# Attention: probabilities times values with 32-column stationaries on four output strips, in one core's MoE tower

## The chip, the cores and the metric

One core of one Trainium2 chip runs the whole kernel. The time is the device time in microseconds of one execution. A core has five engines that run side by side and meet at semaphores: PE (TensorE, matrix products; its weight loads are listed apart as PEld), ACT (ScalarE), DVE (VectorE), POOL (GpSimd) and SP (which here issues DMAs).

## The reference

The program is two transformer blocks over 16 batches of 128 tokens, width 256. Block 0: token merging by a strided convolution with a layer norm, windowed attention (window 64, 16 heads of 16), a mixture of 16 experts with a shared MLP. Block 1: causal attention, a mixture of 64 experts. The change lies in both attentions, whose core is

```python
scores = jnp.einsum('bqhd,bkhd->bhqk', qc, k) / scale
scores = jnp.where(causal[None, None], scores, NEG_INF)
attn = jax.nn.softmax(scores, axis=-1)
out_c = jnp.einsum('bhqk,bkhd->bqhd', attn, v).reshape(B, CHUNK, H * D)
```

and, in block 0, the same with each query limited to the 64 keys up to its own.

## The kernel before

The sequence after merging is 128 tokens, so one batch is one tile of 128 queries by 128 keys for each of 16 heads. Two batches form a pair; there are 8 pairs in each block (`pairs`). All numbers are float32. The work of a pair is spread over two turns of a loop. Every turn has two **steps**: the first computes the scores of batch 0 of pair i and finishes batch 1 of pair i - 1, the second computes the scores of batch 1 of pair i and finishes batch 0 of pair i. So 32 steps finish a batch, 16 in each block; the last of each block (pair 7, batch 1) has no scores beside it.

A step goes over four groups of four heads, b = 0 to 3 (`step`; head(b, j) = 8 (j // 2) + 2 b + j % 2). On PE, for each b:

- `scores` (L816): two products of 32 rows by 128 columns, moving 256 columns, into a score bank;
- `turn_probs` (L826): four transposes of the exponentials of the batch being finished, into one of two turn banks (waits for the copy of group b - 2 out of that bank);
- `values` of group b - 1 (L841): four products, whose stationary is a 128x128 slice of `v_wide`. That tile holds the 16 value columns of each head with 128 zero columns behind them, so a slice of 128 columns has one head's values in the place of that head and zeros elsewhere. All 16 heads thus add into the same 128 output partitions of `mix_bank`. The last group's values come after the loop.

ACT has the same four groups in its own `step`: `keep_turned` (L1196) copies a turn bank into `probsT`, then `exponentials` (L1187) takes four heads of the scores that DVE has masked and whose maximum it has taken (`greatest`, L1442). DVE puts its normalisations, layer norms and the routing between its four `greatest`. The order on each engine is written out by hand; semaphores tie the engines (`turned`, `pv_done`, `exp_done`, `max_done`, `mix_done`).

Between the steps PE runs full-width products: after the first step in block 0 `turn_inverse` (L869), `turn_x` (L766), `spread_inverse` (L876), `conv` (L775) and `project_out` (L886); after the second step `turn_normed` (L783), which waits for a layer norm through DVE and POOL, `route` (L902) and the projections (L794, L802). In block 1 the projections of q and k stand between `spread_inverse` and `project_out`, and after the second step come only `route` and `project_v`. `keep_v` (L1177) copies the new values into `v_wide` and waits for all values of the pair before.

Of the kernel before, what the change touches and what calls it, by code (L numbers as in the profile page):

```python
# [24 lines left out]
ACT = mybir.ActivationFunctionType  # L25
AX = mybir.AxisListType

P = 128
D = 256
DC = D // P  # L30
HEADS = 16
HD = D // HEADS
# [5 lines left out]
SBANKS = HEADS // HEADS_PER_BANK  # L38
# [5 lines left out]
def wait(eng, sem, count):  # L44

    if not isinstance(count, int) or count > 0:
        eng.wait_ge(sem, count)
# [104 lines left out]
def build(nc, a, out):  # L152
    B, TOK, _ = a["x"].shape
    S = TOK // 2
    PAIRS = B // 2
    NE0, _, F0 = a["L0_ffn_w_gate"].shape
    NE1, _, F1 = a["L1_ffn_w1"].shape
    K0, K1 = 2, 3
    N = B * S
# [12 lines left out]
    with ctx:  # L172
        def sb(name, shape, dt=F32):
            return ctx.enter_context(nc.sbuf_tensor(name, shape, dt))

        def sem(name):
            return ctx.enter_context(nc.semaphore(name))
# [10 lines left out]
        score_bank, turn_bank, mix_bank = bank[0:2], bank[2:4], bank[4]  # L188
# [25 lines left out]
        kT = sb("kT", [P, DC, 2, 2, P])  # L214


        HALF = (P // HD) * (P + HD)
        v_wide = sb("v_wide", [P, 2 * DC, HALF])
        probsT = sb("probsT", [P, SBANKS, BANK])
        neg_max = sb("neg_max", [P, 2, HEADS])  # L220
        exp_sum = sb("exp_sum", [P, 2, HEADS])
# [111 lines left out]
        const_p, const_d, prep_full, prep_free = sem("const_p"), sem("const_d"), sem("prep_full"), sem("prep_free")  # L333

        layers = []
        for n in range(2):
            L = Layer(sem, n)
# [36 lines left out]
        def front(L, i, k):  # L374

            return k % 2, i * (L.NF // 2) + k // 2
# [6 lines left out]
        def head(b, j):  # L383

            return 8 * (j // 2) + 2 * b + j % 2
# [342 lines left out]
        def _(pe):  # L728
# [77 lines left out]
            def scores(L, i, t, b):  # L806
                if t == 0 and b == 0:

                    for k in (1, 2):
                        fb, n = front(L, i, L.KF + k)  # L810
                        wait(pe, L.front_free[fb], n + 1)

                wait(pe, L.max_done, 8 * i + 4 * t + b - 1)
                row = 32 * b
                for m in range(DC):
                    last = pe.matmul(score_bank[b % 2][:, 2 * m * P:2 * (m + 1) * P], qT[row:row + 32, m, t, :],  # L816
                                     kT[row:row + 32, m, t, :, :], start=True, stop=True)
                last.then_inc(L.score_full, 1)

            def turn_probs(L, i, t, b):  # L820
                n = 8 * i + 4 * t + b

                wait(pe, L.exp_done, n + 1)
                wait(pe, L.turned, n - 1)
                for j in range(HEADS_PER_BANK):
                    last = pe.transpose(turn_bank[b % 2][:, j * P:(j + 1) * P], probs[:, t, head(b, j), :], ident[:, :])  # L826
                last.then_inc(L.turn_full, 1)

            def values(L, i, t, b):


                wait(pe, L.turned, 8 * i + 4 * t + b + 1)
                if b == 0:

                    fb, fn = front(L, i, L.KF + 3)
                    wait(pe, L.front_free[fb], fn + 1)
                    wait(pe, L.mix_done, i)
                for j in range(HEADS_PER_BANK):
                    m, own = divmod(head(b, j), P // HD)
                    col = (2 * m + t) * P  # L840
                    last = pe.matmul(mix_bank[:, col:col + P], v_wide[:, DC * t + m, own * P:(own + 1) * P],  # L841
                                     probsT[:, b, j * P:(j + 1) * P], start=b == 0 and j == 0,
                                     stop=b == SBANKS - 1 and j % 2 == 1, skip_group_check=True)
                last.then_inc(L.pv_done, 1)

            def step(L, s, a, beside):


                for b in range(SBANKS):
                    if s:  # L850
                        scores(L, *s, b)
                    if a:
                        turn_probs(L, *a, b)
                        if b >= 1:
                            values(L, *a, b - 1)
                    beside(b)
                if a:
                    values(L, *a, SBANKS - 1)

            def back_job(L, i, k):  # L860

# [54 lines left out]
            def pairs(L):  # L916
                def body(i):
# [9 lines left out]
                    def beside_second(b):  # L927
                        if b == SBANKS - 1 and before_:
                            turn_ffn_in(L, i - 1)

                    step(L, (i, 0) if now else None, (i - 1, 1) if before_ else None, beside_first)
                    if before_:
                        turn_inverse(L, i - 1)
# [13 lines left out]
                    if now:  # L947
                        step(L, (i, 1), (i, 0), beside_second)
                    else:
                        beside_second(SBANKS - 1)  # L950
# [185 lines left out]
        def _(act):  # L1136
            def from_front(L, i, k):

                b, n = front(L, i, k)
                wait(act, L.front_full[b], n + 1)  # L1140
                return front_bank[b], L.front_free[b]
# [30 lines left out]

            def keep_v(L, i):

                wait(act, L.pv_done, 8 * i)
                bk, free = from_front(L, i, L.KF + 3)
                act.activation(v_wide[:, :, :].rearrange("p g (j n) -> p g j n", n=P + HD)[:, :, :, 0:HD],  # L1177
                               bk[:, :].rearrange("p (g j d) -> p g j d", g=2 * DC, d=HD), ACT.Copy).then_inc(free, 1)

            def exponentials(L, i, t, b):  # L1180
                if b == 0:
# [9 lines left out]
            def keep_turned(L, i, t, b):  # L1191
                n = 8 * i + 4 * t + b

                wait(act, L.turn_full, n + 1)
                wait(act, L.pv_done, n - 3)
                act.activation(probsT[:, b, :], turn_bank[b % 2][:, :], ACT.Copy).then_inc(L.turned, 1)  # L1196

            def step(L, s, a, beside):

                for b in range(SBANKS):  # L1200
                    if a:
                        keep_turned(L, *a, b)
                    beside(b)
                    if s:
                        exponentials(L, *s, b)
# [29 lines left out]
            def pairs(L):  # L1235
                def body(i):
# [14 lines left out]
                    if now and L is L0:  # L1251
                        keep_v(L0, i)
# [6 lines left out]
                    if now and L is L1:  # L1259
                        keep_v(L1, i)  # L1260
# [89 lines left out]
        def _(dve):  # L1350
# [8 lines left out]
            keep_weights(0, 2)  # L1359


            dve.memset(v_wide[:, :, :], 0.0).then_inc(const_d, 1)
            dve.memset(ones_b[:, :], 1.0)
            dve.wait_ge(const_p, 19)
            dve.tensor_scalar(row_id[:, 1:2], row_id[:, 0:1], HD.bit_length() - 1, 1, ALU.logical_shift_right,
# [86 lines left out]

            def normalise(L, i):

                wait(dve, L.pv_done, 8 * i + 8)

                wait(dve, L.back_free, i * L.NB + 2)
                dve.tensor_tensor(mixedT[:, :, :], mix_bank[:, :].rearrange("p (c n) -> p c n", c=DC),
                                  inv_rows[:, :, :], ALU.mult).then_inc(L.mix_done, 1)
# [118 lines left out]
            def pairs(L):  # L1578
                def body(i):
# [24 lines left out]
                    if before_:  # L1604
                        normalise(L, i - 1)
# [204 lines left out]
```

## Time and profile before

| | |
|---|---|
| median of 3 runs | 1480.03 us (1472.63 to 1480.41) |
| profiled execution | 1485.31 us, span 1483.5 us, mean granted clock 0.936 |
| PE busy | 1346.4 us, 91% |
| ACT busy | 565.6 us, 38% |
| DVE busy | 537.7 us, 36% |
| POOL busy | 360.4 us, 24% |
| L841, values: PE | 139.7 us, 1024 records, mean 282 ns |
| attention of block 0 / block 1 in the span | about 33 to 321 us / 672 to 921 us |

Busy is the time in which an engine has an instruction running; records of PE overlap, and a float32 product has two records. The granted clock is the share of TensorE's full clock that was let through: 1.00 is 2.4 GHz, 0.50 is 1.2 GHz. The profiled execution is one run; the median of the others is 5.3 us below it.

### The profile page before, as it was taken

The page shows a single profiled execution, that of the slowest core. Times are in us where ns is not written, and L with a number is a line of the kernel's source. Part 1 is how long each engine was busy: PE and PEld are TensorE (multiplying, and loading weights), DVE is VectorE, ACT ScalarE, POOL GpSimd, SP SyncE. Part 2 cuts the span into 40 slices and gives each one's busy share as a digit, 9 for nine tenths or more (in the row PEclk, how much of TensorE's full clock was granted, in tenths as well). Part 3 has the DMA queues.
Part 4 walks back from the last instruction along what each step waited for, and adds up shares of the span by engine and source line. Part 5 has one row for each costly group of instructions (what it writes and reads, how often), then busy time and mean ns, then how long its engine had stood idle before and what let it go on. Part 6 is the DMA issues. An engine that isn't in the chain of part 4 may idle for free.

```text
span 1483.5 us, 25790 instructions
## 1 busy us (share of the span) xinstructions
PE 1346.4 (91%) x7680; PEld 1102.3 (74%) x7680; DVE 537.7 (36%) x2675; ACT 565.6 (38%) x1960; POOL 360.4 (24%) x343
## 2 busy tenths in 40 slices
PE   6899999987798898879999997499999999999996
PEld 4677777764677777557787775388888888888885
DVE  4355555542244343333556554211212212112120
ACT  1666665641122122035766663123223232232231
POOL 2123333221044434400222213112112122121121
PEclk8899999987898889999999899599999999999998
DMA  9700000000255555351000001289998899999992
GB/s 335 278 15 30 29 29 29 15 22 28 85 134 104 139 120 118 64 195 62 22 16 9 8 7 46 70 263 300 288 303 290 288 307 286 295 299 286 305 289 73
DMA packets 148815, 218.04 MB, mean 147 GB/s; under 512 B 9603, under 2 KB 117093, under 8 KB 148736
## 3 DMA queue, kind: packets, MB, share of 16 engines
q1 hardware_dynamic: 129824, 197.18, 39.0%
q0 software_dynamic: 18944, 20.28, 8.1%
q8 instruction: 23, 0.38, 0.1%
q14 instruction: 24, 0.20, 0.0%
HBM read 178.51 MB, written 45.19 MB: 151 GB/s over the span
## 4 chain that ended last, share of the span: by engine, by line
PE 76%; DVE 6%; issue 6%; DMA 4%; ACT 4%; POOL 2%; SPq 0%; POOLq 0%; DVEq 0%; ACTq 0%
PE bank L1103 16%; PE bank L1116 15%; PE bank L816 8%; PE bank L841 5%; PE bank L794 4%; PE bank L826 4%; PE bank L1043 4%; PE bank L997 3%; PE bank L1118 3%; ACT probs L1187 2%; PE bank L886 2%; PE bank L775 2%; DMA stream<-arena,slot_token 2%; PE bank L1089 2%; PE bank L1007 1%
## 5 line engine op out<-in xcount | busy, mean ns | idle before, releaser
L1342 ACT ACTIVATE dhidT<-bank,b1T 128x128 f32<-128x128 f32 x512 | 145.9, 368 | 357.4 <-PE bank L1103 357.4
L1103 PE MATMUL bank<-probsT,arena 128*128 128x128 f32 x2048 | 241.7, 277 | 0.0
L1103 PEld LDWEIGHTS bank<-probsT,arena 128*128 128x128 f32 x2048 | 236.0, 194 | 0.6 <-issue 0.3
L1116 PE MATMUL bank<-arena,dhidT 128*128 128x256 f32 x1024 | 231.7, 379 | 0.0
L1116 PEld LDWEIGHTS bank<-arena,dhidT 128*128 128x128 f32 x1024 | 189.7, 190 | 23.5 <-issue 0.3
L719 POOL DMA_INDIRECT stream<-probsT,slot_token x64 | 98.9, 1545 | 424.4 <-DMA stream<-probsT,slot_token 371.4
L1187 ACT ACTIVATE probs<-probs,neg_max 128x128 f32<-128x128 f32 x512 | 198.0, 390 | 10.4 <-DVE neg_max L1442 10.1
L1771 DVE TENSOR_SCALAR probsT<-bank,slot_gate 128x256 f32<-128x256 f32 x64 | 30.9, 484 | 407.1 <-PE bank L1118 400.7
L1442 DVE CUSTOM_DVE_ANT_0 probs<-bank,mask 128x128 f32<-128x128 f32 x512 | 117.3, 285 | 124.1 <-PE bank L816 122.5
L816 PE MATMUL bank<-kT,qT 32*128 32x256 f32 x512 | 145.4, 409 | 4.5 <-DVE neg_max L1442 2.1
L633 POOL DMA_INDIRECT rows<-ffn_in,scatter_i x80 | 79.9, 999 | 257.8 <-DVE scatter_i L1564 208.9
L841 PE MATMUL bank<-probsT,v_wide 128*128 128x128 f32 x1024 | 139.7, 282 | 1.5 <-ACT probsT L1196 1.3
L1196 ACT ACTIVATE probsT<-bank 128x512 f32<-128x512 f32 x128 | 75.1, 589 | 154.1 <-PE bank L826 153.6
L841 PEld LDWEIGHTS bank<-probsT,v_wide 128*128 128x128 f32 x1024 | 128.5, 197 | 2.2 <-ACT probsT L1196 2.1
L816 PEld LDWEIGHTS bank<-kT,qT 32*128 32x128 f32 x512 | 86.2, 190 | 38.5 <-issue 20.4
L1187 ACT ACTIVATION_READ_ACCUMULATOR probs<-probs,neg_max 128x1 f32 x512 | 97.2, 190 | 0.0
L1055 PE MATMUL bank<-arena 128*128 128x256 f32 (+3 forms) x288 | 71.8, 398 | 18.8 <-DVE arena L1713 18.8
L690 POOL DMA_INDIRECT stream<-arena,slot_token x48 | 72.9, 1518 | 63.8 <-DVE arena L1713 51.9
L826 PEld LDWEIGHTS bank<-ident,probs 128*128 128x128 f32 x512 | 55.3, 144 | 40.8 <-issue 36.5
L826 PE MATMUL bank<-ident,probs 128*128 128x128 f32 x512 | 85.5, 291 | 0.0
L1318 ACT ACTIVATE arena<-bank 128x320 f32<-128x320 f32 (+1 forms) x48 | 20.9, 436 | 165.8 <-PE bank L1043 165.8
L1055 PEld LDWEIGHTS bank<-arena 128*128 128x128 f32 (+3 forms) x288 | 48.6, 176 | 35.6 <-DVE arena L1713 22.1
(171 smaller groups left out, 1750.5 us busy)
## 6 DMA issues: line engine op xcount, KB each, us to landing
arena<-L_ffn_w SPq DMA_DIRECT2D x128, 1024.0 KB, 7.2
rows<-zeros SPq DMA_DIRECT2D x13, 1024.0 KB, 13.1
drows<-rows SPq DMA_DIRECT2D x64, 132.0 KB, 7.6
arena<-L_ffn_w_gate SPq DMA_DIRECT2D x16, 352.0 KB, 3.8
arena<-L_ffn_w_up SPq DMA_DIRECT2D x16, 352.0 KB, 4.4
early<-rows SPq DMA_DIRECT2D x16, 264.0 KB, 2.7
early<-x SPq DMA_DIRECT2D x8, 512.0 KB, 3.8
arena<-L_ffn_w_down SPq DMA_DIRECT2D x16, 256.0 KB, 3.2
```

Of the source, the lines that this page charges most:

```text
L633: g.indirect_dma_start(L.rows, bass.IndirectOffsetOnAxis(ap=scatter_i[:, k, t:t + 1], axis=0), ffn_in[:, t, :], None, bounds_check=L.E * L ...
L719: g.indirect_dma_start(stream, bass.IndirectOffsetOnAxis(ap=slot_token[:, u, 0:1], axis=0), dy[:, u % 2, :], None, bounds_check=N + NCT * ...
L816: last = pe.matmul(score_bank[b % 2][:, 2 * m * P:2 * (m + 1) * P], qT[row:row + 32, m, t, :], kT[row:row + 32, m, t, :, :], start=True, s ...
L826: last = pe.transpose(turn_bank[b % 2][:, j * P:(j + 1) * P], probs[:, t, head(b, j), :], ident[:, :])
L841: last = pe.matmul(mix_bank[:, col:col + P], v_wide[:, DC * t + m, own * P:(own + 1) * P], probsT[:, b, j * P:(j + 1) * P], start=b == 0 a ...
L1055: mm = pe.matmul(bank[6 + (NCT * u + s) % 2][0:m, 0:D], hidT[u][0:fm, j, r:r + m], down_w[u][0:fm, j, :], start=j == 0, stop=j == NFT - 1)
L1103: mm = pe.matmul(bank[2 + 2 * (u % 2) + half][:, jj * P:(jj + 1) * P], w1_sb[u][:, c, j * P:(j + 1) * P], drowsT[:, u % 2, c, :], start=c ...
L1116: pe.matmul(bank[6 + u % 2][:, 0:D], dhidT[:, u % 2, j, :], w2_sb[u][:, j, :], start=j == 0, stop=False)
L1187: last = act.activation(probs[:, t, hd, :], probs[:, t, hd, :], ACT.Exp, scale=-1.0, bias=neg_max[:, t, hd:hd + 1], accum_out=exp_sum[:, t ...
L1196: act.activation(probsT[:, b, :], turn_bank[b % 2][:, :], ACT.Copy).then_inc(L.turned, 1)
L1342: last_ = act.activation(dhidT[:, u % 2, j, :], bank[2 + 2 * (u % 2) + half][:, jj * P:(jj + 1) * P], ACT.Gelu, bias=b1T[:, j, bass.ds(e, 1)])
L1442: last = dve.tensor_tensor_reduce(probs[:, t, hd, :], score_bank[b % 2][:, j * P:(j + 1) * P], L.mask[:, :], -1.0, 3e38, ALU.add, ALU.min, ...
```

## The change

- `v_wide` (4 x 1152 columns) becomes `v_pad` (4 x 8 x 32 columns): 32 columns per head, its 16 value columns in the left or the right half and zeros in the other half.
- A product of `values` has a 32-column stationary and writes 32 of the 128 output partitions, strip b for group b. The two heads of a strip add into it. The number of products is as before, 16 for each batch.
- `values` runs once for each batch, after all four groups of `turn_probs`, and takes the four strips in turn for each j. It therefore waits for the fourth copy of ACT.
- `pv_done` counts 2 a pair instead of 8, and what waits for it is adapted; the first group's copy of the next batch still waits for all values of the last.
- `keep_v` writes the same 512 elements a partition in another pattern, and the memset at the start covers 1024 columns instead of 4608.

```diff
--- before.py
+++ after.py
@@ -214,8 +214,8 @@
         kT = sb("kT", [P, DC, 2, 2, P])
 
 
-        HALF = (P // HD) * (P + HD)
-        v_wide = sb("v_wide", [P, 2 * DC, HALF])
+        STRIP = 2 * HD
+        v_pad = sb("v_pad", [P, 2 * DC, (P // HD) * STRIP])
         probsT = sb("probsT", [P, SBANKS, BANK])
         neg_max = sb("neg_max", [P, 2, HEADS])
         exp_sum = sb("exp_sum", [P, 2, HEADS])
@@ -826,21 +826,21 @@
                     last = pe.transpose(turn_bank[b % 2][:, j * P:(j + 1) * P], probs[:, t, head(b, j), :], ident[:, :])
                 last.then_inc(L.turn_full, 1)
 
-            def values(L, i, t, b):
-
-
-                wait(pe, L.turned, 8 * i + 4 * t + b + 1)
-                if b == 0:
-
-                    fb, fn = front(L, i, L.KF + 3)
-                    wait(pe, L.front_free[fb], fn + 1)
-                    wait(pe, L.mix_done, i)
+            def values(L, i, t):
+
+
+                wait(pe, L.turned, 8 * i + 4 * t + SBANKS)
+                fb, fn = front(L, i, L.KF + 3)
+                wait(pe, L.front_free[fb], fn + 1)
+                wait(pe, L.mix_done, i)
                 for j in range(HEADS_PER_BANK):
-                    m, own = divmod(head(b, j), P // HD)
+                    m, r = divmod(j, 2)
                     col = (2 * m + t) * P
-                    last = pe.matmul(mix_bank[:, col:col + P], v_wide[:, DC * t + m, own * P:(own + 1) * P],
-                                     probsT[:, b, j * P:(j + 1) * P], start=b == 0 and j == 0,
-                                     stop=b == SBANKS - 1 and j % 2 == 1, skip_group_check=True)
+                    for b in range(SBANKS):
+                        own = 2 * b + r
+                        last = pe.matmul(mix_bank[b * STRIP:(b + 1) * STRIP, col:col + P],
+                                         v_pad[:, DC * t + m, own * STRIP:(own + 1) * STRIP], probsT[:, b, j * P:(j + 1) * P],
+                                         start=j == 0, stop=r == 1, skip_group_check=True)
                 last.then_inc(L.pv_done, 1)
 
             def step(L, s, a, beside):
@@ -851,11 +851,9 @@
                         scores(L, *s, b)
                     if a:
                         turn_probs(L, *a, b)
-                        if b >= 1:
-                            values(L, *a, b - 1)
                     beside(b)
                 if a:
-                    values(L, *a, SBANKS - 1)
+                    values(L, *a)
 
             def back_job(L, i, k):
 
@@ -1172,10 +1170,10 @@
 
             def keep_v(L, i):
 
-                wait(act, L.pv_done, 8 * i)
+                wait(act, L.pv_done, 2 * i)
                 bk, free = from_front(L, i, L.KF + 3)
-                act.activation(v_wide[:, :, :].rearrange("p g (j n) -> p g j n", n=P + HD)[:, :, :, 0:HD],
-                               bk[:, :].rearrange("p (g j d) -> p g j d", g=2 * DC, d=HD), ACT.Copy).then_inc(free, 1)
+                act.activation(v_pad[:, :, :].rearrange("p g (s a d) -> p (g s) a d", a=4, d=HD)[:, :, 0:4:3, :],
+                               bk[:, :].rearrange("p (g r d) -> p g r d", r=2, d=HD), ACT.Copy).then_inc(free, 1)
 
             def exponentials(L, i, t, b):
                 if b == 0:
@@ -1192,7 +1190,7 @@
                 n = 8 * i + 4 * t + b
 
                 wait(act, L.turn_full, n + 1)
-                wait(act, L.pv_done, n - 3)
+                wait(act, L.pv_done, 2 * i + t)
                 act.activation(probsT[:, b, :], turn_bank[b % 2][:, :], ACT.Copy).then_inc(L.turned, 1)
 
             def step(L, s, a, beside):
@@ -1359,7 +1357,7 @@
             keep_weights(0, 2)
 
 
-            dve.memset(v_wide[:, :, :], 0.0).then_inc(const_d, 1)
+            dve.memset(v_pad[:, :, :], 0.0).then_inc(const_d, 1)
             dve.memset(ones_b[:, :], 1.0)
             dve.wait_ge(const_p, 19)
             dve.tensor_scalar(row_id[:, 1:2], row_id[:, 0:1], HD.bit_length() - 1, 1, ALU.logical_shift_right,
@@ -1452,7 +1450,7 @@
 
             def normalise(L, i):
 
-                wait(dve, L.pv_done, 8 * i + 8)
+                wait(dve, L.pv_done, 2 * i + 2)
 
                 wait(dve, L.back_free, i * L.NB + 2)
                 dve.tensor_tensor(mixedT[:, :, :], mix_bank[:, :].rearrange("p (c n) -> p c n", c=DC),
```

PE in the first step of block 0 for which both halves exist (scores of pair 1, batch 0; values of pair 0, batch 1), from the third group on. `bank2` and `bank3` are the turn banks, `bank4` is `mix_bank`; square brackets give the semaphores waited for. Before:

```order
L816 MATMUL bank0<-kT,qT 128x256 [waits max_done_0]
L826 MATMUL bank2<-ident,probs 128x128 [waits turned_0,exp_done_0]
L841 MATMUL bank4<-probsT,v_wide 128x128 [waits turned_0]
L816 MATMUL bank1<-kT,qT 128x256 [waits max_done_0]
L826 MATMUL bank3<-ident,probs 128x128 [waits turned_0,exp_done_0]
L841 MATMUL bank4<-probsT,v_wide 128x128 [waits turned_0]
L869 MATMUL bank7<-ident,exp_inv 16x128 [waits inv_done_0]
```

The same stretch in the changed program:

```order
L816 MATMUL bank0<-kT,qT 128x256 [waits max_done_0]
L826 MATMUL bank2<-ident,probs 128x128 [waits turned_0,exp_done_0]
L816 MATMUL bank1<-kT,qT 128x256 [waits max_done_0]
L826 MATMUL bank3<-ident,probs 128x128 [waits turned_0,exp_done_0]
L841 MATMUL bank4<-probsT,v_pad 32x128 [waits front_free_01,turned_0]
L841 MATMUL bank4<-probsT,v_pad 32x128 x15
L867 MATMUL bank7<-ident,exp_inv 16x128 [waits inv_done_0]
```

Each row stands for the first product of its job; the others of a job follow it without a wait. The values of groups 1 to 3 no longer stand between the transposes and the next scores; all sixteen stand behind the last transpose, and behind one wait for `turned`.

## Rows read from the trace of the kernel before

**Rows 1.** Stretches: length, busy of PE, PEld, DVE, ACT, POOL, granted clock, DMA

```profile
139.70:149.93 10.23, 10.23 (x70) 8.22 (x69) 4.46 (x37) 7.90 (x35) 0.00 (x0) 1.00 0.00 0
157.92:170.06 12.14, 10.65 (x70) 8.48 (x69) 10.44 (x51) 9.01 (x37) 7.79 (x10) 1.00 0.00 1
```

**Rows 2.** Timeline of PE, block 0, first step: start, length, work

```profile
139.70 1.13 PE L816 MATMUL bank<-kT,qT 32*128 32x256 f32 x4
141.34 1.12 PE L816 MATMUL bank<-kT,qT 32*128 32x256 f32 x4
...
142.89 1.06 PE L841 MATMUL bank<-probsT,v_wide 128*128 128x128 f32 x8
143.87 1.12 PE L816 MATMUL bank<-kT,qT 32*128 32x256 f32 x4
...
148.95 1.14 PE L841 MATMUL bank<-probsT,v_wide 128*128 128x128 f32 x8
149.93 0.38 PE L869 MATMUL bank<-ident,exp_inv 128*16 128x128 f32 x2
150.15 0.60 PE L766 MATMUL bank<-ident,early 128*128 128x128 f32 x4
```

**Rows 3.** Timeline of ACT, same step

```profile
141.62 0.60 ACT L1196 ACTIVATE probsT<-bank 128x512 f32<-128x512 f32 x1 [2.28 <-PE bank L826]
...
143.65 0.57 ACT L1196 ACTIVATE probsT<-bank 128x512 f32<-128x512 f32 x1
...
148.24 0.60 ACT L1196 ACTIVATE probsT<-bank 128x512 f32<-128x512 f32 x1 [0.41 <-PE bank L826]
```

**Rows 4.** Timeline of PE's weight loads, behind the first scores of that step

```profile
140.75 0.42 PEld L826 LDWEIGHTS bank<-ident,probs 128*128 128x128 f32 x4 [0.33 <-issue]
```

**Rows 5.** Timeline of PE, block 0, end of the second step

```profile
167.51 1.06 PE L841 MATMUL bank<-probsT,v_wide 128*128 128x128 f32 x8
170.06 0.65 PE L783 MATMUL bank<-ident,normed 128*128 128x128 f32 x4 [1.49 <-DVE normed L1389]
```

**Rows 6.** Timeline of PE, block 1, last values of a second and a first step

```profile
776.83 1.06 PE L841 MATMUL bank<-probsT,v_wide 128*128 128x128 f32 x8
...
790.30 1.16 PE L841 MATMUL bank<-probsT,v_wide 128*128 128x128 f32 x8
```

**Rows 7.** Timeline of ACT, the last copy in the same two steps

```profile
775.70 0.60 ACT L1196 ACTIVATE probsT<-bank 128x512 f32<-128x512 f32 x1 [0.33 <-PE bank L826]
...
789.67 0.58 ACT L1196 ACTIVATE probsT<-bank 128x512 f32<-128x512 f32 x1
```

**Rows 8.** Instructions of the tile v_wide: the memset at the start

```profile
L1362 DVE MEMSET v_wide<- x1: 3898/3898/3898, 8.3 to 8.3; 128x4608 f32 x1
```

**Rows 9.** Timeline of PE, block 1, a first step with a slow clock

```profile
812.41 1.12 PE L816 MATMUL bank<-kT,qT 32*128 32x256 f32 x4 [0.35 <-ACT kT L1169]
...
815.59 1.91 PE L841 MATMUL bank<-probsT,v_wide 128*128 128x128 f32 x8
```

**Rows 10.** Stretches with columns as in rows 1: clock before, in falls

```profile
812.41:815.59 3.18, 3.18 (x16) 2.22 (x17) 2.57 (x17) 0.71 (x2) 0.00 (x0) 1.00 0.00 0
815.59:822.19 6.60, 6.60 (x27) 5.31 (x25) 3.11 (x23) 5.17 (x24) 0.92 (x2) 0.50 0.00 0
303.59:313.83 10.24, 10.24 (x31) 7.09 (x30) 3.63 (x22) 3.99 (x17) 2.87 (x4) 0.50 0.08 30
```

**Rows 11.** Timeline of PE, block 0, the fall after two waits

```profile
300.19 1.12 PE L876 MATMUL bank<-exp_invT,own_rows 16*128 16x256 f32 x4 [0.77 <-ACT exp_invT L1212]
302.79 3.04 PE L886 MATMUL bank<-wT,mixedT 128*128 128x256 f32 x8 [1.48 <-DVE mixedT L1458]
...
313.57 1.24 PE L816 MATMUL bank<-kT,qT 32*128 32x256 f32 x4
```

**Rows 12.** Timeline of PE, block 0, the same work at full clock

```profile
156.10 1.89 PE L886 MATMUL bank<-wT,mixedT 128*128 128x256 f32 x8
...
162.09 1.13 PE L816 MATMUL bank<-kT,qT 32*128 32x256 f32 x4
```

## Prediction

> **What bounds the kernel now.** I read the page for the busy shares, then the granted clock by stretches, then the timelines of PE and ACT for whole pairs. PE has the largest share by far, 91%, and in attention it is almost never idle: a first step of block 0 is 10.23 us long and PE is busy for all of it, at the full clock [rows 1]. So PE bounds the steps, and a reader would expect any saving on PE to come out at the end. The timeline of one step says more. A group of scores and transposes takes 1.64 us (139.70 to 141.34), eight records of values 0.98 us (142.89 to 143.87) [rows 2]; four of the first and four of the second are the 10.2 us and some waits for a change of operation. ACT beside it needs 2.03 us for a group, one copy and four exponentials (141.62 to 143.65), and starts with its first copy 1.92 us into the step; its last copy starts 8.54 us in, of which 0.41 us is a wait for PE [rows 3]. ACT could have started it at 141.62 + 3 x 2.03 = 147.71. **PE has only about half a microsecond more to do than ACT in such a step.** In block 1 it has none: in the first step the last copy starts at 789.67 without a wait and the last values at 790.30, 0.63 us later [rows 6, 7]; the second has a wait of 0.33 us before its last copy. And the second step of block 0 ends in a wait of PE: the last values are issued at 167.51, and PE then stands for 1.49 us until DVE's layer norm lets it transpose at 170.06 [rows 5].
>
> **Values as 32-column products.** Sixteen products of two records each are issued for a batch as before. The full array does them at 0.98/8 = 0.12 us a record [rows 2], 3.9 us a step. What 32-column strips take, no row shows. If the strips run in turn, a record of 128 moving columns costs what it does now: 32 x 0.12 = 3.8 us. If all four run side by side it is a quarter, 0.96 us. I take the middle, 16 x 0.12 = 1.9 us, for this reason: a float32 product has two records for the same strip, one behind the other, so that only the second record of one strip and the first of the next are left to run together. Both ends are kept for the range.
>
> **Changing the width.** Behind the scores, which use 32 rows, the weight loads of the next operation stand for 0.33 us [rows 4]. Where the width of the stationary changes (128 columns, then 16 for L869, then 128 again) nothing of the kind is to be seen: eight records of L841 take 0.98 us and the two of L869 0.22 us [rows 2]. I cost the two new changes of a step at nothing. The Trainium skill ("TensorEngine Tiling (Array Packing)", Key Properties) states that changing the tiling mode drains the engine. By that rule two drains of 0.33 us in 32 steps would be 21 us more; the trace agrees for rows and not for columns.
>
> **Values behind the last copy.** Now PE runs the four groups without values in 4 x 1.64 = 6.6 us and then waits for ACT's fourth copy; the first three quarters of the values no longer cover ACT. By step:
> - Block 0, first: the copy starts at 147.71, values 0.63 us later at 148.34, and end at 150.2; before, at 149.93 [rows 2]. +0.3 us.
> - Block 0, second: values started at 167.51 end at 169.4, before 170.06, so the wait for the layer norm hides them. 0.
> - Block 1, first: start as before at 790.30, 1.9 us instead of 0.98. +0.9 us.
> - Block 1, second: copy 0.33 us earlier at 775.37, values from 776.0 to 777.9; before 776.83 + 0.98 = 777.8. +0.1 us.
>
> That is 1.3 us for a pair of each block, 8 pairs: +10 us. The last step of each block has no exponentials: 4 x (0.5 + 0.98) = 5.9 us become 2.0 + 0.6 + 1.9 = 4.5 us (a group of 1.64 us less its scores of 1.12 leaves 0.5 for the transposes [rows 2]), -3 us for both. The memset was 3.90 us for 4608 columns [rows 8] and has 1024 now; PE's convolution covers it nearly to its end, 0. `keep_v` writes as many elements, 0, and it follows the last values as before. **With the clock as it is: +7 us.**
>
> **The clock.** This is the largest term. The granted clock went from 1.00 to 0.50 within attention only at certain places. One is a first step of block 1: behind a wait of 0.35 us PE ran scores, transposes, scores, transposes from 812.41 to 815.59 at 1.00, no full-width product among them, and then 6.60 us at 0.50 [rows 9, 10]. The other is the end of block 0's pairs: waits of 0.77 and 1.48 us with only short products between, then 10.24 us at 0.50 [rows 10, 11]. Where the same scores and transposes came directly behind full-width products (L886 at 156.10), the clock stayed at 1.00, and also over the wait of 1.49 us in rows 5, which has full-width values on its near side [rows 1, 5]. The changed step has only scores and transposes for 6.6 us, then PE waits for ACT for 2.0 us (148.34 less 139.70 + 6.6), then come products that fill a quarter of the width. That is worse than each place where the clock fell, and it is in every step. I expect **a fall in each of the 32 steps**, ended by the full-width products between the steps.
>
> Price of one: from L886 at 302.79 to the scores at 313.57, 10.78 us; the same work at full clock, 156.10 to 162.09, 5.99 us: 4.8 us [rows 11, 12]. This is the nearest, since it too begins with PE waiting and needs full-width work to end. Low end: 6.60 us at half clock, 3.3 us lost. High end: it also lasts through the 6.2 us from 149.93 to 156.10 [rows 2, 12], half of it on average, 4.8 + 3.1 = 7.9 us. In the second steps of block 0 the wait of 1.49 us takes up as much of it. 32 x 4.8 - 8 x 1.5 = **+142 us** (+94 to +241).
>
> **Sum:** 7 + 142 = +149 us on the profiled execution's 1485.3 us; that is 5.3 us above the median shown, so against the median 1480.0 + 149 = **1629 us**, with 1581 to 1728 from the price of a fall.
>
> **Rivals.**
> - *The strips run in turn and the clock falls.* 3.8 us for 1.9: 24 steps x 1.9 = 46 us, 8 x 1.3 us where the wait no longer hides it (167.51 + 3.8 against 170.06), 4 us in the last steps: +60. Half of the extra work at half clock is 30 more. 1629 + 90 = 1719 us. For it: no row shows two strips at once. Chance 0.10.
> - *The strips run in turn, the clock holds.* 1480 + 7 + 60 = 1547 us. Against: longer values on a quarter of the width do nothing for the clock. 0.08.
> - *The clock holds, two records at a time.* 1487 us, which is at the edge of 0.5%, about what a measurement of this kernel can tell from no change. 0.10.
> - *Faster: four strips side by side, clock held.* Place: the end of each step; price: values in 0.96 us. Block 0 first steps 148.34 + 0.96 = 149.3, -0.6; block 1 first 0; block 1 second 776.0 + 0.96 = 777.0, -0.8: -11 us, and -5 us in the last two: 1464 us. It decides if the sixteen products take under some 1.3 us and the clock is at 1.00 through the steps; more than this cannot be gained, since ACT's last copy starts where it does. 0.10. The Trainium skill ("TensorE: Matmul & The Clock Gate", Part 3, Measured speedup vs the span model) gives 2.38 times for three column strips of 512 columns. By that factor alone 3.8 us become 1.6 us, and with the clock held the time is about 1480 us; no run here shows it yet.
>
> **How the numbers follow.** The forecast has 0.62; with the first rival, 0.72 for a clock that falls. Faster 0.10 (the last rival). The third rival lies at the edge, so 0.07 of its 0.10 is no change and 0.03 slower: slower 0.62 + 0.10 + 0.08 + 0.03 = 0.83. The range leaves out the fastest case and the upper part of the first: 1486 to 1730 us.
>
> **What the profile after would show.** Right: granted clock at 0.50 in each pair, its mean over the attention stretches near 0.75, PE idle for 2 to 3 us before L841 released by ACT's L1194 (the former L1196), 32 records of L841 in about 1.9 us where the clock is 1.00, ACT's groups still 2.03 us apart. Wrong: a clock of 1.00 through the steps (then 1464 to 1547 us by the length of L841), values that take 3.8 us (strips in turn) or about 1 us, or ACT's last copy earlier than 8 us after a step's start, which would mean that ACT did not bound it.

## Result and profile after

| | before | changed |
|---|---|---|
| median | 1480.22 us (1472.63 to 1484.3, 4 runs) | 1536.11 us (1534.16 to 1539.0, 4 runs) |
| span of the profiled execution | 1483.5 us | 1534.6 us |
| mean granted clock | 0.936 | 0.871 |
| L841, busy of PE | 139.7 us | 49.0 us |

The ratio is 1.0376, with a 95% interval of 1.0341 to 1.0412: 56 us slower. The forecast was 1629 us, so the sign was right and the size too large by 93 us.

The page of the changed kernel: busy shares, then the shares of the chain that ended last, then the group of the values (busy, mean ns of one | idle before it, what ended it).

```profile
PE 1350.3 (88%) x7680; PEld 1066.2 (69%) x7680; DVE 525.8 (34%) x2675; ACT 562.8 (37%) x1960; POOL 360.8 (24%) x343
...
PE 66%; ACT 10%; DVE 8%; issue 7%; DMA 4%; POOL 3%; SPq 0%; DVEq 0%; POOLq 0%; ACTq 0%
...
L841 PE MATMUL bank<-probsT,v_pad 128*32 128x128 f32 x1024 | 49.0, 351 | 52.2 <-ACT probsT L1194 52.2
```

The values lost 91 us of busy time, and in front of them stand 52.2 us of waiting for ACT, in place of 1.5 us. Yet PE's total is as large as before (1346.4 us): other work took up what was saved. The stretches of both attentions show by what. Before:

```profile
33.00:328.70 295.70, 277.42 (x1601) 222.46 (x1600) 159.60 (x941) 178.27 (x661) 78.64 (x94) 0.96 0.16 60
657.20:916.20 259.00, 247.10 (x1433) 197.21 (x1432) 135.96 (x857) 166.83 (x641) 48.75 (x64) 0.95 0.10 34
```

And changed (columns as in [rows 1]: length, busy of five engines, granted clock, DMA):

```profile
31.80:369.50 337.70, 290.82 (x1600) 214.96 (x1600) 155.01 (x941) 178.25 (x661) 79.39 (x94) 0.77 0.15 54
694.10:970.00 275.90, 241.78 (x1432) 172.47 (x1432) 135.54 (x857) 164.05 (x641) 48.95 (x65) 0.79 0.09 32
```

The attentions are 42.0 and 16.9 us longer; the rest of the program differs by under 8 us. A granted clock of 0.77 over 337.7 us is 2 x 0.23 x 337.7 = 155 us at 1.2 GHz; the four rows give 24 and 26 us before, 155 and 116 us changed. A stretch at 1.2 GHz is called a fall below: the two attentions have 8 of them before and 25 after.

PE's timeline of the changed kernel in block 0: the end of a second step, and the first step behind it.

```profile
139.61 1.08 PE L841 MATMUL bank<-probsT,v_pad 128*32 128x128 f32 x32 [1.95 <-ACT probsT L1194]
142.29 1.11 PE L783 MATMUL bank<-ident,normed 128*128 128x128 f32 x4 [1.60 <-DVE normed L1387]
...
144.76 5.61 PE L794 MATMUL bank<-normedT,wT 128*128 128x256 f32 x16
...
152.03 1.13 PE L816 MATMUL bank<-kT,qT 32*128 32x256 f32 x4
...
160.86 1.08 PE L841 MATMUL bank<-probsT,v_pad 128*32 128x128 f32 x32 [2.10 <-ACT probsT L1194]
161.87 0.39 PE L867 MATMUL bank<-ident,exp_inv 128*16 128x128 f32 x2
162.09 1.75 PE L766 MATMUL bank<-ident,early 128*128 128x128 f32 x8
163.78 2.07 PE L874 MATMUL bank<-exp_invT,own_rows 16*128 16x256 f32 x4
165.78 5.36 PE L775 MATMUL bank<-conv_wT,early 128*128 128x256 f32 x16
170.97 1.89 PE L884 MATMUL bank<-wT,mixedT 128*128 128x256 f32 x8
172.79 1.13 PE L816 MATMUL bank<-kT,qT 32*128 32x256 f32 x4
```

All 32 records of values take 1.01 us (160.86 to 161.87). They start 8.83 us into the step (160.86 less 152.03). ACT's timeline of that step shows why: the last copy starts 8.00 us into it (forecast: 8.01), and the copies are 2.02 us apart.

```profile
153.97 0.60 ACT L1194 ACTIVATE probsT<-bank 128x512 f32<-128x512 f32 x1 [2.29 <-PE bank L826]
...
158.01 0.58 ACT L1194 ACTIVATE probsT<-bank 128x512 f32<-128x512 f32 x1
160.03 0.59 ACT L1194 ACTIVATE probsT<-bank 128x512 f32<-128x512 f32 x1
```

The step itself runs at 1.00; then the clock falls behind the wait, in the full-width work between the steps. The stretches of that timeline:

```profile
143.19:152.03 8.84, 8.84 (x34) 7.41 (x33) 3.64 (x24) 3.21 (x6) 0.00 (x0) 0.69 0.00 0
152.03:162.09 10.06, 7.96 (x71) 5.58 (x71) 5.29 (x44) 8.12 (x37) 0.06 (x1) 1.00 0.00 0
162.09:171.00 8.91, 8.91 (x31) 6.70 (x30) 1.11 (x2) 2.63 (x6) 3.95 (x4) 0.62 0.34 120
```

### The profile page after: what moved, and what is told of

Its sections match the earlier page's. It is cut to its first block, busy times and chain, and to the rows that moved or that the text cites. A ratio compares the mean times of both kernels' runs of the same rounds, so it can differ in the third digit from the quotient of the medians.

```text
span 1534.6 us, 25800 instructions
## 1 busy us (share of the span) xinstructions
PE 1350.3 (88%) x7680; PEld 1066.2 (69%) x7680; DVE 525.8 (34%) x2675; ACT 562.8 (37%) x1960; POOL 360.8 (24%) x343
## 4 chain that ended last, share of the span: by engine, by line
PE 66%; ACT 10%; DVE 8%; issue 7%; DMA 4%; POOL 3%; SPq 0%; DVEq 0%; POOLq 0%; ACTq 0%
PE bank L1101 15%; PE bank L1114 14%; ACT probs L1185 7%; PE bank L794 6%; PE bank L1041 3%; PE bank L995 3%; PE bank L841 3%; PE bank L1116 3%; PE bank L816 3%; PE bank L775 2%; PE bank L884 2%; ACT probsT L1194 2%; PE bank L874 2%; DMA stream<-arena,slot_token 2%; PE bank L1087 2%
## 5 line engine op out<-in xcount | busy, mean ns | idle before, releaser
L816 PE MATMUL bank<-kT,qT 32*128 32x256 f32 x512 | 152.3, 424 | 2.8 <-DVE neg_max L1440 2.3
L841 PE MATMUL bank<-probsT,v_pad 128*32 128x128 f32 x1024 | 49.0, 351 | 52.2 <-ACT probsT L1194 52.2
L826 PE MATMUL bank<-ident,probs 128*128 128x128 f32 x512 | 92.5, 310 | 0.0
L826 PEld LDWEIGHTS bank<-ident,probs 128*128 128x128 f32 x512 | 60.6, 154 | 43.9 <-issue 31.0
L607 POOL TENSOR_SCALAR var_eps<-moments 128x2 f32<-128x2 f32 x40 | 8.8, 221 | 297.3 <-DVE moments L1380 297.3
L841 PEld LDWEIGHTS bank<-probsT,v_pad 128*32 128x32 f32 x1024 | 36.4, 139 | 59.3 <-ACT probsT L1194 39.1
```

What stands on the lines that cost most here:

```text
L841: last = pe.matmul(mix_bank[b * STRIP:(b + 1) * STRIP, col:col + P], v_pad[:, DC * t + m, own * STRIP:(own + 1) * STRIP], probsT[:, b, j * ...
```

## The experiments

Ten kernels, each compared with runs of the kernel before on the same chip. Two theories of the clock stand against each other at first: it is let go by the wait for ACT at the end of every step (the order), or by products of a quarter of the width. Later ones ask how much of the loss the clock is, and what the strips bring without it. The letters in the expectations are each run's own. Where a kernel has extra products, they are of full width and write columns of `mix_bank` (or of a front bank) that are overwritten before they are read.

**The order alone** (`e1_order`). Full-width stationaries as before, but all values behind the fourth copy:

```diff
-                        if b >= 1:
-                            values(L, *a, b - 1)
                     beside(b)
                 if a:
-                    values(L, *a, SBANKS - 1)
+                    for b in range(SBANKS):
+                        values(L, *a, b)
```

> The change's order with the old width: full 128-column stationaries, all sixteen products of a batch behind ACT's fourth copy. Theory A (narrow products on top of the wait lower the clock; the order alone costs only the lost cover): the values end 2.3, 1.3, 2.9 and 2.1 us later in the four kinds of step, 8.6 us a pair of each block, so 1480 + 69 = about 1550 us, and since 3.9 us of full-width work closes every step the clock falls in fewer than 15 of the 32 steps. Theory B (PE's wait alone makes the clock fall, whatever the width): as many falls as in the changed kernel (25 in attention), so 1550 + 60 = about 1610 us.

Measured: 1571.53 us (1567.79 to 1578.9), ratio 1.0621 (1.0546 to 1.0697). The clock fell 26 times, without a single product of values of a quarter of the width, for 2 x (0.15 x 353.2 + 0.09 x 298.3) = 160 us:

```profile
32.00:385.20 353.20, 315.09 (x1601) 254.68 (x1600) 155.23 (x941) 177.88 (x661) 82.40 (x97) 0.85 0.14 52
711.20:1009.50 298.30, 256.96 (x1433) 204.11 (x1432) 135.23 (x857) 163.65 (x641) 52.09 (x68) 0.91 0.09 30
```

The number of falls is that of the higher expectation, the time lies between the two. So the wait, behind scores and transposes alone, is enough to make it fall. The falls are shorter than the changed kernel's (160 us for 271): here they run out in the full-width values, as PE's timeline shows, 6.58 us (165.72 to 172.30) where 3.6 are needed at full clock, and L766 behind them is at full clock again.

```profile
165.72 6.74 PE L841 MATMUL bank<-probsT,v_wide 128*128 128x128 f32 x32 [2.10 <-ACT probsT L1195]
172.30 0.38 PE L868 MATMUL bank<-ident,exp_inv 128*16 128x128 f32 x2
172.52 1.37 PE L766 MATMUL bank<-ident,early 128*128 128x128 f32 x8
```

**The width alone** (`e2_width`). The changed kernel's strips and `v_pad`, but the values of a group behind its own copy, as before:

```diff
-            def values(L, i, t):
+            def values(L, i, t, b):
...
-                wait(pe, L.turned, 8 * i + 4 * t + SBANKS)
+                wait(pe, L.turned, 8 * i + 4 * t + b + 1)
...
-                    for b in range(SBANKS):
```

> The change's width with the old order: 32-column strips, each group's four products one group after its transposes, so no wait for ACT at the end of a step, but one strip at a time. Four products take 8 x 0.107 = 0.86 us for 0.98. Theory A: no full-width product is left within a step, so the clock falls in most steps although PE does not wait; about 1540 us, 1500 to 1600. Theory B: PE does not wait, so no more falls than before, and 1465 to 1480 us.

Measured: 1488.85 us (1482.34 to 1494.83), ratio 1.0052 (1.0021 to 1.0084), with 5 falls and as long at 1.2 GHz as the kernel before, 51 us. Narrow products without the wait do not cost the clock. Nor do the strips gain, for products in one strip follow each other as slowly as full-width ones; eight of them take 0.99 us (143.22 to 144.21), as in [rows 2]. And something is lost in front of them: from the transposes to the values it is 0.59 us here and 0.50 in the kernel before, which waits for the same copy there. Four groups make some 0.4 us a step. That is what the steps at full clock show, from their first scores to the next step's: 18.58 us for 18.22 (block 0, first), 18.19 for 17.80 and 14.13 for 13.68 (block 1), and only in the second steps of block 0, which end in the wait for a layer norm, 18.74 for 18.86. Over eight pairs this makes some 8 us. Here, then the transposes of the kernel before, whose values follow at 142.89 [rows 2]:

```profile
142.63 0.66 PE L826 MATMUL bank<-ident,probs 128*128 128x128 f32 x4
143.22 1.06 PE L842 MATMUL bank<-probsT,v_pad 128*32 128x128 f32 x8
144.21 1.13 PE L816 MATMUL bank<-kT,qT 32*128 32x256 f32 x4
```

```profile
142.39 0.66 PE L826 MATMUL bank<-ident,probs 128*128 128x128 f32 x4
```

**The four strips one after another** (`e5_serial`). The changed kernel with the loops over j and b exchanged, so that the eight records of a strip come together:

```diff
-                for j in range(HEADS_PER_BANK):
-                    m, r = divmod(j, 2)
-                    col = (2 * m + t) * P
-                    for b in range(SBANKS):
+                for b in range(SBANKS):
+                    for j in range(HEADS_PER_BANK):
+                        m, r = divmod(j, 2)
+                        col = (2 * m + t) * P
```

> The changed kernel with the strips one after the other instead of in turn: eight records to one strip, then the next. If the 1.01 us for 32 records in the changed kernel comes from the four strips running side by side, neighbours must be of different strips, and the values now take 32 x 0.107 = 3.4 us at full clock: 2.4 us more in 24 steps, some 5 us where the wait for the layer norm hides them no longer, 1536 + 60 = about 1595 us if the clock falls as in the changed kernel. If the clock counts PE's running time and not the width of its products, its falls get shorter, as with the full-width values in the same order (160 us at 1.2 GHz in attention for 271), and the time is 1555 to 1570 us. If products overlap whatever their strip, it stays at 1536 us.

Measured: 1535.58 us (1531.37 to 1540.67), ratio 1.0368 (1.0304 to 1.0432), the same as the changed kernel. The total says "overlap whatever the order"; the timeline says something else. The values of the first step take 4.39 us here (153.99 to 158.38), all of it at a granted clock of 0.50, and L841 has 116.5 us of busy time for 49.0:

```profile
153.99 4.46 PE L841 MATMUL bank<-probsT,v_pad 128*32 128x128 f32 x32 [2.10 <-ACT probsT L1194]
158.38 0.60 PE L867 MATMUL bank<-ident,exp_inv 128*16 128x128 f32 x2
158.77 1.46 PE L766 MATMUL bank<-ident,early 128*128 128x128 f32 x8
160.16 1.13 PE L874 MATMUL bank<-exp_invT,own_rows 16*128 16x256 f32 x4
```

Where the clock is at 1.00 they take 2.39 us (776.15 to 778.54), more than the 1.01 us of strips in turn and less than the 3.4 us expected:

```profile
776.15 2.46 PE L841 MATMUL bank<-probsT,v_pad 128*32 128x128 f32 x32 [1.66 <-ACT probsT L1194]
778.54 1.10 PE L900 MATMUL bank<-router,ffn_inT 128*128 128x64 f32 x8
```

The single records of these values show how. Within a strip they start one at a time, 0.11 us apart, but the first record of the next strip (776.616) starts with the fifth of the one before (776.610). So the second half of one strip runs beside the first half of the next. The overlap depends on the order, but it does not need immediate neighbours of different strips.

What the longer values cost, shorter falls give back: L874 and what follows are at full clock, and the time at 1.2 GHz is 170 us for 271, with 28 falls. By my estimate from these numbers, 1.4 us more for each of 32 batches is 44 us, and 101 us less at half clock is worth up to 50: two differences that cancel. A total alone would have misled here.

**The wait filled** (`e3_fill`, `e4_spread`). Eight extra products a batch stand where PE would wait; in the first all eight right ahead of the values, in the second two behind each group's transposes:

```diff
+                    if a and s and b < SBANKS - 1:
+                        fill(L, *a, 2)
                 if a:
+                    if s:
+                        fill(L, *a, 2)
                     values(L, *a)
```

> The changed kernel with eight 128x128 products of weights in each step between the last transposes and the values, 1.8 us at full clock, into columns of the mix bank that the values overwrite; they add nothing to the result and take the place of PE's wait of 2 us. Theory A (the clock is the whole loss): far fewer falls, mean clock of the attention above 0.9, and 1465 to 1490 us, at or under the kernel before. Theory C (the loss is the wait for ACT itself): 1536 us or a little more.

> As the run with eight filling products, but two behind each of the four groups of transposes. Theory A: 1465 to 1490 us, with no more falls than with all eight together. Theory C: 1536 us or more, and up to 1560 where the filling delays the scores for DVE and ACT.

Measured: 1484.41 us (1480.49 to 1496.63), ratio 1.005 (1.001 to 1.0089), and 1475.25 us (1466.59 to 1487.88), ratio 0.9979 (0.9938 to 1.002). Work added that computes nothing makes the changed kernel 52 and 61 us faster. The wait before L841 went from 52.2 to 7.7 and 12.4 us. In the first, the clock over the attentions:

```profile
33.30:331.60 298.30, 274.88 (x1840) 210.61 (x1840) 155.12 (x941) 177.12 (x661) 79.26 (x94) 0.92 0.16 60
653.20:915.20 262.00, 244.96 (x1672) 185.00 (x1672) 135.34 (x857) 164.16 (x641) 48.76 (x64) 0.90 0.10 33
```

**All waits filled** (`e6_fill_waits`). As `e4_spread`, with seven products more before `turn_normed`, eight before each of the last two `project_out` of a block and four before the last batch's values:

> The run with filling products behind each group of transposes, and such products also in the other waits of the attention: seven before the transposes that wait for block 0's layer norm, eight before the output projection of each block's last two turns, four before the last batch's values. Theory A: block 0's remaining falls (64 us at 1.2 GHz) go, for 1450 to 1465 us, under the kernel before. Rival: what is left there is hidden in those waits, and the time stays at 1475 us.

```diff
                     if next_ and L is L0:
+                        if now:
+                            fill_mix(L0, i, 1, 7)
                         turn_normed(L0, i + 1)
...
                     if before_:
+                        if not next_:
+                            fill(L, front_bank[0][:, 0:P], 8)
                         project_out(L, i - 1)
```

Measured: 1462.46 us (1458.92 to 1466.18), ratio 0.9876 (0.983 to 0.9922): 18 us faster than the kernel before, and 2 us from the 1464 us of the rival "faster". Four falls are left. Stretches, and a first step (L849 is the extra product, L898 what was L884):

```profile
31.40:318.60 287.20, 274.81 (x1962) 217.01 (x1962) 158.41 (x941) 177.50 (x661) 78.80 (x95) 0.98 0.18 65
647.40:895.30 247.90, 230.55 (x1696) 178.23 (x1696) 136.31 (x857) 165.27 (x641) 49.02 (x65) 0.97 0.10 35
```

```profile
146.03 0.69 PE L849 MATMUL bank<-wT 128*128 128x128 f32 x4
146.96 1.08 PE L841 MATMUL bank<-probsT,v_pad 128*32 128x128 f32 x32 [0.25 <-ACT probsT L1212]
147.97 0.39 PE L881 MATMUL bank<-ident,exp_inv 128*16 128x128 f32 x2
...
154.03 1.89 PE L898 MATMUL bank<-wT,mixedT 128*128 128x256 f32 x8
155.85 1.12 PE L816 MATMUL bank<-kT,qT 32*128 32x256 f32 x4
```

From the end of the values to the end of `project_out` it is 7.88 us here (147.97 to 155.85) and 10.92 in the changed kernel (161.87 to 172.79, where the next scores start): this fall costs 3.0 us.

**Two controls.** Is it the filling alone that gains over the kernel before? `e9_before_filled` has the same edit as the last diff, in the kernel before. And do the strips gain, or only the order? `e10_order_filled` is `e6_fill_waits` with full-width stationaries, as in `e1_order`.

> The kernel before, old order and width, with 7 extra full-width products before turn_normed and 8 before project_out of the last pair of each block, in the waits that stand before falls of its clock. Theory A (what gained 18 us in e6_fill_waits over the kernel before is the clock held in these waits, and the strips with their wait are even): 1460 to 1468 us, at 1.2 GHz for under 20 us of the attention stretches where it was 51. Theory B (the narrow strips themselves give it: values in 1.01 us a batch for 0.98 us behind the last copy in the old order, but 3 us less work a step where PE and not ACT bounds the step): 1475 to 1482 us, no more than 5 us from the kernel before.

> e6_fill_waits with the full-width stationaries in place of the strips: all values behind the fourth copy, 3.9 us a batch for 1.01 us, and the same filling. With the clock held the whole difference must be the length of the values: 24 steps x 2.9 = 70 us, 8 steps in block 0 where a wait for the layer norm of about 1.5 us takes up as much x 1.4 = 11 of it not... so 1462 + 60 to 80 = 1522 to 1542 us, at 1.2 GHz for under 40 us. If falls of the clock, not the length of the values, were most of what e1_order lost (1571), this comes out under 1510 us.

Measured: 1479.08 us (1474.34 to 1484.62), ratio 1.0009 (0.9985 to 1.0034), and 1541.77 us (1541.3 to 1543.45), ratio 1.0437 (1.0397 to 1.0478). These products bring the kernel before nothing. But they do not hold its clock: two of three falls in block 0 are gone, the five in block 1 are as many as before, and 41 us at 1.2 GHz are left of 51 (27 in `e6_fill_waits`). The first expectation's condition, under 20 us, was not met, so this run does not part the clock from the strips.

The timelines do so in part. In steps at full clock it is, from the first scores to the next step's, 17.75 us in `e6_fill_waits` for 18.22 in the kernel before (block 0, first), 18.74 for 18.86 (block 0, second), 18.44 for 17.80 (block 1, first) and 12.62 for 13.68 (block 1, second). That is 1.0 us less for a pair of each block, some 8 us of the 18. Most of the rest is the kernel before's own falls: one of its first steps in block 1, for instance, takes 20.85 us at a mean clock of 0.84, for 17.80.

With the clock held in both `e6_fill_waits` and `e10_order_filled` (0.98 and 0.96 in the latter), strips against full width are 79 us; PE's timeline has 3.64 us (162.21 to 165.85) for the same 32 records, against 1.01. 32 x 2.63 = 84 us, less what the waits for the layer norm take up.

```profile
162.21 3.81 PE L841 MATMUL bank<-probsT,v_wide 128*128 128x128 f32 x32 [0.37 <-ACT probsT L1213]
165.85 0.38 PE L882 MATMUL bank<-ident,exp_inv 128*16 128x128 f32 x2
```

**The wait shortened** (`e7_copies`, `e8_both`). In the first step's four groups DVE makes two of the copies, so ACT is done earlier; the second kernel has the filling of `e6_fill_waits` as well, with one product for two behind the groups of these steps:

```diff
+            def keep_turned_d(L, i, b):
...
+                dve.tensor_copy(probsT[:, b, :], turn_bank[b % 2][:, :]).then_inc(L.turned_d, 1)
...
-                    if a:
+                    if a and not (a[1] == 1 and b % 2 == 1):
                         keep_turned(L, *a, b)
```

> The changed kernel with two of ACT's four copies in each first step (groups 1 and 3 of batch 1) moved to DVE. If ACT's chain sets where the values start, they start about 1 us earlier in the 14 first steps with scores, PE's wait is shorter, and the time is 1505 to 1525 us. If DVE's queue or the clock sets it, 1536 us or more.

> Both: copies of the first steps shared with DVE, and filling products in all waits (one behind each group in the first steps, where the wait is shorter). Theory A with ACT's chain: 1435 to 1455 us, 2 to 3% under the kernel before. Rival: 1460 us or more, as the sharing gains nothing once the clock is held.

Measured: 1487.49 us (1481.95 to 1498.09), ratio 1.004 (1.0008 to 1.0072), and 1460.65 us (1457.8 to 1464.95), ratio 0.9861 (0.9815 to 0.9907). The first gained more than expected, 49 us. In its trace the wait of a first step is 1.25 us for 2.10, and the fall behind it is short: the values are at half clock, everything from L884 on at full. At 1.2 GHz the attentions spend 171 us for the changed kernel's 271.

```profile
151.45 1.93 PE L851 MATMUL bank<-probsT,v_pad 128*32 128x128 f32 x32 [1.25 <-DVE probsT L1460]
153.31 0.60 PE L877 MATMUL bank<-ident,exp_inv 128*16 128x128 f32 x2
153.70 1.48 PE L767 MATMUL bank<-ident,early 128*128 128x128 f32 x8
155.12 1.13 PE L884 MATMUL bank<-exp_invT,own_rows 16*128 16x256 f32 x4
```

With the filling, the shared copies bring 2 us, inside the intervals: the rival of that expectation held. So most of what `e7_copies` gained was the clock. The comparison is not quite clean, since `e8_both` has 37 us at 1.2 GHz for 27 and less filling in its first steps. Both kernels of 1460 to 1462 us beat the kernel before.

## Why the prediction was right in sign and wrong in size

**Right: ACT sets the start of the values.** Last copy 8.00 us into the step for 8.01, PE waiting about 2 us, 2.02 us a group. Only the values' start behind that copy was 0.2 us late (0.83 for 0.63).

**Wrong: "I take the middle, 16 x 0.12 = 1.9 us".** Measured 1.01 us; all four strips run side by side. The reason given, that the two records of a float32 product follow each other in their strip and leave only neighbours to pair, does not hold. Single records of L841 in `e6_fill_waits` start four at a time, within 50 ns, and the next four some 110 ns after the first: eight rounds of about 0.12 us, the price of one full-width record. The low end, 0.96 us, was the right value, and with it the whole of "with the clock as it is: +7 us" turns to the last rival's -16; `e6_fill_waits` measured -18 against the kernel before. That these two agree is in part luck: about half of the 18 us is clock that the kernel before loses (see the controls), and in the steps the strips bring some 8 us, where that rival had 11. By section Measured speedup vs the span model of "TensorE: Matmul & The Clock Gate" in the Trainium skill, three column strips of 512 columns give 2.38 times; here four strips of 128 give 3.64/1.01 = 3.6.

**Wrong, without effect here: the change of width costs nothing.** `e2_width` shows 0.09 us from 128 columns to 32 behind transposes. The rows given for "nothing" may hide such a gap: eight records take 0.98 us in front of L869's 16 columns, but 0.90 where a 128-column product follows (776.83 to 777.73 in the kernel before). In the changed kernel PE waits for ACT at that place in any case.

**Right in kind, wrong in number: "a fall in each of the 32 steps".** 25 stretches at 1.2 GHz, one of them behind each attention's start. In block 0 there are 15, nearly two a pair; in block 1 10, about one a pair. The second steps of block 1, with little full-width work around them and a shorter wait, mostly keep the clock: values at 751.13 behind a wait of 1.44 us take 1.01 us, those of the first step at 764.53 behind 2.81 us take 1.86.

```profile
751.13 1.08 PE L841 MATMUL bank<-probsT,v_pad 128*32 128x128 f32 x32 [1.44 <-ACT probsT L1194]
752.14 1.10 PE L900 MATMUL bank<-router,ffn_inT 128*128 128x64 f32 x8
...
764.53 1.93 PE L841 MATMUL bank<-probsT,v_pad 128*32 128x128 f32 x32 [2.81 <-ACT probsT L1194]
766.39 0.59 PE L867 MATMUL bank<-ident,exp_inv 128*16 128x128 f32 x2
```

**Too large: the price of one, 4.8 us.** Against `e6_fill_waits`, which has 4 falls, the changed kernel has 21 more and is 1536.1 - 1462.5 = 73.6 us slower: 3.5 us each; the one measured by itself above is 3.0. The low end of 3.3 us was nearer. The time at 1.2 GHz was forecast well, a mean clock near 0.75 for 0.77 and 0.79; what it costs was not: 243 us more of it than in `e6_fill_waits` cost 74 us. [Rows 11] was a fall in which PE had work in all 10.2 us, [rows 10]. In the changed kernel PE waits in part of it. The sum over its 25 stretches at 1.2 GHz, of which PE is busy for 234.39 us of 270.70:

```profile
sum 270.70, PE 234.39 PEld 173.69 DVE 94.23 ACT 127.37 POOL 60.23; mean PE 9.38 PEld 6.95 DVE 3.77 ACT 5.09 POOL 2.41
```

Work at half clock loses half its time, 117 us here and 10 in what is left in `e6_fill_waits`, yet the kernels differ by 74. The other 33 us lie, I take it, in work that is slower in front of a wait for ACT or DVE that would have been longer, or are what the filling itself costs `e6_fill_waits`. This is argued from the sums; no run shows it.

**The sum again.** Of the 93 us between forecast and result, 23 are the values (+7 to -16). Of the clock's +142 against 74: (32 - 21) x 4.8 = 53 are the number, 21 x 1.3 = 27 the price, less the 12 us that I had taken off for the layer norm's wait. The 2 us left are the rival's -16 against the measured -18. The split is rough. If the some 9 us that the kernel before loses to its own falls are counted with the clock, the values are 16 of the 93 and the clock 77; the clock is the larger part either way.

**Wrong in reason: narrow products as part of the cause.** The text named scores and transposes alone, the wait, and quarter-width values together. `e1_order` and `e2_width` part them: the wait with its narrow run-up does it, the width of the values does not. What the width changes is the length of the fall. Whether the wait alone would do it is open: no run keeps the wait and puts full-width work in place of the narrow run-up. The wait for a layer norm before L783 adds a second gap right behind (1.60 us at 142.29).

## What to carry to other kernels

Work that an engine does while it waits for another is not free time to be saved: shortening PE's products where ACT bounds the step turned 91 us of busy time into waiting, and the waiting lowered the clock for the full-width work behind it. Before you cut PE's work beside another engine, ask what is left to keep its clock up, and try the cut once with throwaway products in the gap: here that turned 56 us of loss into 18 us of gain. Products with few output columns are worth putting side by side in different strips of 32, and issued in turn: 32 records took 1.01 us so, 2.39 us strip after strip, 3.64 us at full width. In one strip alone they gain nothing.

## What the runs showed of the hardware

- Four column strips in turn: 32 float32 records of 128 columns in 1.01 us. The same records strip after strip take 2.39 us at full clock (`e5_serial`), at full width 3.64 us (`e10_order_filled`). Eight records in one strip take 0.99 us (`e2_width`).
- Going from transposes with a 128-column stationary to products with 32 columns took 0.59 us for 0.50 (`e2_width` against the kernel before): 0.09 us for the change.
- The clock fell behind waits of PE of about 2 us whose run-up was scores and transposes; behind 2.10 us the next 1.01 us of values was still at 1.00, and the fall came in the work after it (the row at 165.78 above: 5.36 us for L775, 3.72 us in `e6_fill_waits`). In other steps the values themselves were at 0.50 (764.53 above). So its effect can be seen away from its cause.
- The same wait with long values behind it (`e1_order`, `e5_serial`) gave as many falls (26 and 28 for 25), but 160 and 170 us of them for 271.
